# A later copy of q, and loads moved from SyncE's to ScalarE's queue, in the second stage of a graph kernel

### Which function is being tuned?

```python
h = relu(layernorm(x))
x = x + relu(segment_sum(weight * (h @ W)[src], dst))          # first layer
h = relu(layernorm(x))
Q, K, V = h @ Wq, h @ Wk, h @ Wv                               # second layer, 8 heads
score = einsum('ehd,ehd->eh', Q[dst], K[src]) / sqrt(32) + relu(efeat @ W1 + b1) @ W2 + b2
alpha = softmax of score over the edges with the same dst
x = x + segment_sum(alpha * V[src], dst) @ Wo + bo
```

### What was edited?

ScalarE's copy of q and VectorE's multiply and reduction move one pair later; on ScalarE the copy goes ahead of the pair's other copies. The loads of x1 and of open rows leave SyncE's loop and are issued by ScalarE after the first pair of each quad. The first three of each stay on SyncE.

```diff
+        def load_x1(eng, q):
+            if q < NQ:
+                need(eng, spP, pairs_to(q - XQ))
+                eng.dma_start(xquad(q, 1), x1_rows(q)).then_inc(x1_in[q % 4], 16)
+
+        def load_open(eng, q):
+
+            if q < NQ:
+                eng.wait_ge(x1_in[q % 4], 16 * (q // 4 + 1))
+                eng.dma_start(xquad(q, 1)[P - 1:P, :, :].rearrange("o j d -> o (j d)"),
+                              patch_d[QUADS[q][0]:QUADS[q][-1] + 1, :].rearrange("(o j) d -> o (j d)", o=1)
+                              ).then_inc(op_in[q % 4], 16)
...
             for q in range(NQ):
-                load_x1(q + 3)
-                if q > 0:
-                    load_open(q + 2)
                 bulk_turns(sp, ("B", q))
...
                 for i, p in enumerate(pairs_of(q)):
+                    if p > 1:
+                        copy_q(p - 2)
                     copy_hT(p)
-                    if p > 0:
-                        copy_q(p - 1)
                     copy_hd(p)
                     for j in rest[i * half:(i + 1) * half]:
                         relu_b(q + 1, j)
+                    if i == 0:
+                        load_x1(act, q + 3)
+                        if q > 0:
+                            load_open(act, q + 2)
                 if q + 2 < NQ:
                     sqrt(NQ + q + 2, 2 * len(QUADS[q + 2]))
+            copy_q(NP - 2)
             copy_q(NP - 1)
...
-                    multiply(p - 1)
-                    reduce_heads(p - 2)
+                    multiply(p - 2)
+                    reduce_heads(p - 3)
                     if q + 2 < NQ:
                         stats_b(q + 2, i)
...
+            multiply(NP - 2)
+            reduce_heads(NP - 3)
             multiply(NP - 1)
             reduce_heads(NP - 2)
             reduce_heads(NP - 1)
```

More of the change, by code:

```diff
@@ L367, in _ @@
                 bulk_turns(sp, ("A", q))
[L369 to L372, removed]
             store_bias(NO - 1)
[L375 to L381, removed]
             for q in range(3):
                 sp.wait_ge(st_x[(q + 1) % XQ], 16 * len(range((q + 1) % XQ, NQ, XQ)))
-                load_x1(q)
+                load_x1(sp, q)
             sp.wait_ge(st_x[0], 16 * len(range(0, NQ, XQ)))
@@ L390, in _ @@
             for q in range(3):
-                load_open(q)
+                load_open(sp, q)
             for q in range(NQ):
-                load_x1(q + 3)
-                if q > 0:
-                    load_open(q + 2)
                 bulk_turns(sp, ("B", q))
```

### What does the profiler show before the change?

How to read it: one execution, slowest core, us unless ns; L and a number is a source line. 1 busy time by engine, 2 the same in 40 slices (tenths; PEclk the granted TensorE clock), 3 DMA queues, 4 the chain that set the end, 5 groups by cost and what they waited for, 6 DMA issues and landing times.

```text
span 890.1 us, 11842 instructions
## 1 busy us (share of the span) xinstructions
PE 689.8 (78%) x3736; PEld 551.5 (62%) x3736; DVE 601.5 (68%) x1492; ACT 350.0 (39%) x720; POOL 568.8 (64%) x449
## 2 busy tenths in 40 slices
PE   1577787877778548868888887888768799999990
PEld 0455555545455337657777776777656588888880
DVE  6677778677687446766776775855588665566980
ACT  1555555445454135545666565655222011111000
POOL 5777777777774078586767858672456145445773
PEclk9987788778779859989999999999989799999995
DMA  6768988889877637888888888876667534334641
GB/s 198 231 191 261 288 255 251 253 247 311 250 240 234 209 113 245 248 271 270 262 276 256 270 268 274 270 253 213 214 212 238 181 111 134 117 135 151 204 156 53
DMA packets 104091, 196.20 MB, mean 220 GB/s; under 512 B 26330, under 2 KB 75149, under 8 KB 104030
## 3 DMA queue, kind: packets, MB, share of 16 engines
q1 hardware_dynamic: 85166, 159.17, 56.5%
q0 software_dynamic: 18864, 36.29, 13.0%
HBM read 133.16 MB, written 77.47 MB: 237 GB/s over the span
## 4 chain that ended last, share of the span: by engine, by line
DMA 36%; PE 26%; POOL 13%; issue 11%; DVE 10%; SPq 2%; ACT 1%; POOLq 0%; DVEq 0%
DMA out_x<-bulk 31%; PE bank L947 20%; PE bank L951 5%; POOL store L439 4%; POOL x_ring L446 3%; DVE aT L738 3%; DVE st L699 2%; POOL store L454 2%; DMA store<-in_x,src_gather 2%; POOL bulk L282 2%; SPq L266 1%; PE bank L1030 1%; DVE bank L754 1%; POOL out_x L490 1%; DMA x_rows<-x_ring 1%
## 5 line engine op out<-in xcount | busy, mean ns | idle before, releaser
L282 POOL TENSOR_TENSOR bulk<-bulk,bo_all 128x1536 f32<-128x1536 f32 x44 | 157.5, 3580 | 98.4 <-DMA bulk<-in_x 98.1
L738 DVE TENSOR_TENSOR_SCAN aT<-flags,aT,bank 128x512 f32<-128x512 bf16 (+1 forms) x96 | 115.5, 1244 | 112.2 <-PE bank L951 112.2
L490 POOL DMA_INDIRECT out_x<-store,out_scatter x98 | 97.3, 993 | 86.1 <-DVE store L933 61.0
L446 POOL DMA_INDIRECT x_ring<-in_x,out_scatter x98 | 114.9, 1173 | 32.4 <-issue 28.7
L439 POOL DMA_INDIRECT store<-in_x,src_gather x98 | 97.0, 990 | 34.8 <-issue 29.3
L454 POOL DMA_INDIRECT store<-x_rows,slot_gather x98 | 98.2, 1003 | 26.7 <-issue 25.7
L947 PE MATMUL bank<-W_sb,aT 128*128 128x256 f32 x392 | 101.6, 405 | 0.0
L947 PE MATMUL bank<-Wo_sb,aT 128*128 128x256 f32 x392 | 97.0, 378 | 0.0
L947 PE MATMUL bank<-Wk_sb,store 128*128 128x256 f32 x392 | 96.7, 391 | 0.0
L947 PE MATMUL bank<-Wv_sb,store 128*128 128x256 f32 x392 | 91.7, 390 | 5.5 <-ACT store L611 5.5
L947 PE MATMUL bank<-Wq_sb,stage 128*128 128x256 f32 x392 | 92.6, 379 | 0.0
(11 more groups left out here) (161 smaller groups left out, 1148.9 us busy)
## 6 DMA issues: line engine op xcount, KB each, us to landing
bulk<-in_x SPq DMA_DIRECT2D x65, 768.0 KB, 5.3
out_x<-bulk SPq DMA_DIRECT2D x65, 768.0 KB, 6.8
x_ring<-x_rows SPq DMA_DIRECT2D x48, 512.0 KB, 5.9
x_rows<-x_ring SPq DMA_DIRECT2D x24, 512.0 KB, 3.9
flags<-cont_b SPq DMA_DIRECT2D x48, 128.0 KB, 4.8
stage<-in_src SPq DMA_DIRECT2D x24, 196.0 KB
stage<-in_eattr SPq DMA_DIRECT2D x12, 256.0 KB, 5.6
store<-in_x,src_gather POOLq DMA_INDIRECT x98
```

What stands on the lines that cost most here:

```text
L282: engine.tensor_tensor(v, v, bob[:, None, :].to_broadcast([P, BR, D]), ALU.add).then_inc(badd[name], 1)
L446: pool.indirect_dma_start(xrow(t), None, x, bass.IndirectOffsetOnAxis(ap=out_i[:, t:t + 1], axis=0), bounds_check=N - 1, oob_is_err=False) ...
L490: pool.indirect_dma_start(out, bass.IndirectOffsetOnAxis(ap=out_i[:, t:t + 1], axis=0), slot(t), None, bounds_check=N - 1, oob_is_err=Fals ...
L738: ins = nc.vector.tensor_tensor_scan(aT[q % 2][:, c, 0:n], flg[q % 4][:, 0:n], bank[c][:, 0:n], first, ALU.mult, ALU.add)
```

### How fast was the old version?

| what | number |
|---|---|
| median of 3 runs | 895.91 us (890.58 to 896.98) |
| the profiled execution | 892.61 us, span 890.1 us |
| busy over the span: TensorE, VectorE, GpSimd, ScalarE | 78%, 68%, 64%, 39% |
| chain that ended last, share of `out_x<-bulk` | 31% |
| DMA share, 480 to 530 us (second stage) | 0.84 |
| DMA share, 660 to 700 us (only units stream) | 0.67 |

### What was predicted before the run?

The prediction took the stream of untouched rows, a chain of stores on SyncE's queue, to set the end. Only about 3 us at one VectorE wait counted: 895.9 - 3 = 893 us, 883 to 904 in 8 of 10 cases.

### Faster or slower?

New time over old: 1.0083, so slower.

The changed kernel took 900.94 us, the kernel before 893.85 us (medians of 20 runs each): a ratio of 1.0083, 95% interval 1.0061 to 1.0104. The change makes the kernel about 7 us slower, where 893 us was forecast, 3 us less than the 895.9 us then known.

The account below looks back on a forecast made before the run.

Parts of the forecast that it names:

- What bounds the stage: Second stage: the stream of units sets the end, stores following one another, about 6.65 to 6.92 us plus 0.4 us each.
- Traffic from another queue: Second stage, chain of stores: x1 and open-row loads moved off SyncE's queue should hardly stretch it; taken as 0 us.
- The other side: Second stage: x1 beside a store stretches 22 stores by 0.6 us each, about 907 us; over 1% slower given 0.21.
- 3 us to be had where the stream waited for VectorE's add: One spot about 413 to 421 us, where the stream waited for VectorE's bulk add: about 3 us saved.
- Freed engines buy nothing while the stream binds: Second stage: ScalarE freed from 60.7 us of waiting for q, yet the stage stays tied to the stream.
- The earlier open rows: Second stage: open rows loaded earlier can save VectorE up to 22.9 us, but the stage stays tied to the stream.
- The later multiply at the stage's end: Behind the last pair: adds some 1.4 us, hidden inside VectorE's 4.7 us wait for the flags.

### Why was the prediction wrong?

**The main cause.** The change made the kernel 7 us slower because the loads of x1, issued by ScalarE at its own moments, are sometimes in flight when a unit's store is issued. They stretch the time from that store to the next from about 7.4 to about 9 us, in a chain of stores that sets the end. With the loads moved alone the kernel was 1.3% slower (904.73 us); with the later copy of q alone it was the same (893.33 us); with an eighth of x1's bytes the changed kernel fell to 890.66 us, 1.3 us above the kernel before with the same cut. In the profile of the changed kernel three stores had x1 ahead of them, with 8.93 us to the next store in the mean, against 7.39 us for all others: 3 x (8.93 - 7.39) = 4.6 us, where the last unit's add comes 5.8 us later (693.42 against 687.65 us). This account is rough. The third of the three took only 7.7 us, and a period of 6.2 us soon after the second gave some 1 us back. Two more periods, of 9.1 and 9.0 us, have no x1 in the 3 us ahead of them, and the kernel before has one of 9.2 us without any. In these three a 16 KB packet of the profile's instruction queue (q8) moves 5.2 to 6.2 us behind the store's issue, and the store's last packets trail; but other periods with such a packet lasted 7.1 us, so what stretched the three stays open.

**What bounds the stage: right.** The prediction took the second stage to be bound by the stream of units, each store waiting for the one before. Turning load and store around in SyncE's queue, so that a store no longer waits for the one just before it, made the kernel before 1.6% and the changed kernel 5.4% faster (ratios to the kernel before of 0.9539 against 1.0083).

**Traffic from another queue: the step that failed.** The prediction put the cost of x1 on another queue at 0 us, since stores took the same time while x1 and gathers flowed as they did later without them. But all those loads of x1 were issued on SyncE's own queue and right behind a store, where the stream waits for the store to land. The rows compared x1 behind a store with no x1; they said nothing of x1 ahead of one. With x1 on ScalarE's queue 1.7 us behind a store the next store came after 7.2 us; with x1 0.4 us ahead of it, on the same queue, after 9.5 us in the mean, and the kernel took 923.6 us. So on that queue the place in time decides. With x1 ahead of the store on SyncE's queue the kernel took 929.7 us, 36 us more than before, but some 19 of the 36 are the time that SyncE spends on issuing the loads there. The Trainium skill says in "DMA: Bandwidth & Descriptors", section "Issuing engines are not separate DMA queues", that DMAs issued by different engines run on the same 16 DMA engines and interleave; the trace of the changed kernel agrees, with packets of x1 on ScalarE's queue and of units on SyncE's holding 53.4% and 18.2% of the 16 engines in the same 3 us. The same page, under "Queues, rings and completion order", has each DMA engine turn round-robin between queues that have work, which would let x1 share the engines with the store; no run here shows the turns themselves.

**The other side, named but mis-sized.** The prediction's strongest way to a slower kernel was this one, x1 beside a store, with 22 stores at 0.6 us each, a price with no row behind it, and 907 us. What was measured is three stores of the profile at 1.5 us each in the mean, and 901 us. It is not an even tax: ScalarE's moment of issue moves against the stores, and most loads fell where they did no harm.

**3 us to be had where the stream waited for VectorE's add: not there.** This was the only gain in the sum. In the kernel before two neighbouring stores came 10.0 and 4.6 us apart, 14.6 us for two, which is two ordinary periods of 7.3 us. The delay had been made up at once. The later copy alone, which should have brought the 3 us, brought nothing (ratio 1.0006).

**Freed engines buy nothing while the stream binds: right.** ScalarE's wait for q fell from 60.7 to 12.7 us and ScalarE waits 61.3 us for VectorE's numbers of the norm in its place, VectorE 49.5 us for units. The earlier open rows, which might have saved VectorE up to 22.9 us, saved nothing (22.1 us of waiting). That the later copy has a gain was seen only with load and store turned around: there the later copy alone took the ratio to the kernel before from 0.9844 to 0.9622 (880.9 and 861.8 us).

**The later multiply at the stage's end: right.** VectorE still stood 4.9 us waiting for the flags (4.7 before), so the extra step stayed hidden.

### What carries over to other kernels?

Where a chain of transfers that wait for one another sets the end, look at what else is in flight when each link is issued: a load right behind a link was nearly free here, and the same load ahead of it on another queue cost 1.5 to 2.4 us, about the time that its bytes hold the DMA engines (1.6 us in the one seen). Moving a transfer to an idle engine's queue gives up that order; if it has to move, tie its issue to the chain, and check in the trace where it fell. And loosen the chain first: here two swapped lines gained 1.6% where the change lost 0.8%, and only with them did the change pay.

### What did the runs show of the hardware that was not expected?

ScalarE's issue of a DMA does not stand behind arithmetic ahead of it in the program: in a kernel where four norms of 0.6 us stand before a load of x1, the load was issued at 444.40 us, 0.01 us after the first norm began (444.39). With a wait on the norms' semaphore it was issued 1.7 us behind a store.

A second queue did not by itself slow the stores: x1 1.7 us behind a store on ScalarE's queue left a period of 7.2 us, x1 0.4 us ahead of one made it 9.5 us in the mean.
